# Seven turns of convolutions 2 and 4 with six plain products instead of five shared ones, a later wait for the shared bank, the first input by quadrants, and another order of the last 42 turns

## The chip, the cores and the metric

The kernel runs on all 8 cores of one Trainium2 chip. Each core takes one image of 16 channels and 512x512 pixels in float32, and no core needs another's data. The metric is the time on the device of the slowest core, in microseconds (us).

Each core has TensorE (PE, matrix products into the PSUM banks), VectorE (DVE), ScalarE (ACT) and GpSimd (POOL), and SyncE (SP), which here only issues transfers (DMAs). Each works through its own list of instructions in order and waits for the others by semaphores.

## What is computed

Six 3x3 convolutions with 16 channels in three residual blocks, and a bias that depends on the position of row and column:

```
for n in range(3):                       # blocks 0, 1, 2
    y = relu(conv3x3(x, w1[n]) + b1[n])  # convolutions 0, 2, 4
    x = conv3x3(y, w2[n]) + b2[n] + x    # convolutions 1, 3, 5
rel = tril(i - j); pos = max(rel.max(axis=-1), |L_multiplier * init_L|)
nd = log(|c * rel| + 1) / (log(|c * pos| + 1) + 1e-6)
h = relu(nd[..., None] * W1 + b1)        # 32 hidden values for each position
out = x + (h @ W2 + b2).transpose(2, 0, 1)
```

## The kernel before

**Tiles.** A level L is the input of convolution L (level 0 is x, convolution c writes level c+1). It is worked on in 32 steps k. Each step has two tiles of 128 partitions (four quadrants of 32: two image rows by 16 channels) and two strips of 514 columns: `near(L, k)`, and `far(L, k)`, the same rows shifted, so that near and far together hold the rows above and below. Two quadrants of `far(L, k)` are those of `near(L, k)`, and the other two are copied from `near(L, k + 1)`: `hand_on`, which POOL does in two copies (L447), or, in the turns under `FILLING` = 15, POOL one and ACT the other (L557). So convolution c can do step k only when convolution c-1 has done step k+1 and its tile has been handed on. For the last step the two quadrants were kept in DRAM from step 0 and come back by DMA (`complete_last`, L276).

**Turns.** 192 turns (6 convolutions by 32 steps) follow one another in one order for all engines, written out as digits: `FILL`, then the period "054321", then `DRAIN`. This text calls step k of convolution c "c.k". A turn writes one of three pairs of PSUM banks (`SUMS` = 3), so turn j waits in `wait_banks` until what turn j-3 left has been read.

**The products.** Convolutions 0, 1, 3 take three shifts by 8 products of 512 columns (L410). Convolution 5 takes 8 more ahead of them, for the position bias (`position`, L344), from `rows(k)`: 32 hidden values per position which ACT makes in four activations (`hidden_rows`, L517), in a buffer `hidden` or, for late odd steps, in `near0`. Convolutions 2 and 4 (`SHARED`) keep even and odd columns apart, so that one product serves both halves: five groups of 8 products of 256 columns instead of six. The third of the five goes into an extra bank, `shared`, and multiplies sums of neighbouring columns, which DVE (`near_sums`, L697) and POOL (`far_sums`, L437) make first. Afterwards ACT copies the shared bank out with the bias (`read_shared`, L528), DVE adds it to both halves (`add_shared`, L643), and ACT does the relu in place and writes the far tile (L538, L547). Every turn of convolution 2 or 4 waits at its beginning, in `wait_banks`, until the shared bank of the one before has been read.

**Other work.** After convolutions 0: ACT writes near and far with relu straight from PSUM (L543, L549). After 1, 3, 5: DVE adds the residual (L674) and copies the far tile (L687), which for level 4 ACT does (L590). `hidden_rows(0)` stands behind turn 4.0, and the rows of later steps behind a turn of convolution 5, one step ahead at first and two from step 27 on, with both 26 and 27 behind 5.25.

**The start.** SP loads `near(0, 0)` and `near(0, 1)` whole (L295, 514 KB each), and ACT its first weights (L570, 192 KB); both steps of x count on one semaphore, `x_first_in`, which PE, DVE, ACT and POOL wait for. Then come steps 2 and 3 (L262), `far(0, 3)`, weights and so on. `far(0, 0)` to `far(0, 2)` are put together on the core: DVE copies two quadrants of `near(0, k)` (L704, L710), POOL and ACT one each of `near(0, k + 1)` (L462/L468, L562/L568). Meanwhile PE runs 40 products on zeros (`WARMING` = 5 by 8, L422).

## Time and profile before

| what | value |
|---|---|
| time, median of 3 runs | 533.72 us (531.73 to 533.91) |
| time of the profiled execution | 533.01 us |
| its span on the slowest core (core 5) | 531.1 us |
| spans of the 8 cores | 526.8 to 531.1 us |
| busy in core 5: PE / POOL / ACT / DVE | 514.1 / 395.7 / 364.3 / 343.4 us |

The span is from the first to the last instruction of a core; the time of the execution is 1.9 us longer than the slowest core's span. In the rows below, a row of the timeline gives start, duration, engine, line, operation and tiles, the count of merged instructions, and in brackets how long the engine was idle before it and what ended that. The trace records each of these products twice, so 4 products are x8 or two rows x4. Products overlap, so a stall of PE is best read from the starts.

### The profile page before, as it was taken

What the parts mean: (1) busy time and instruction counts of PE and PEld (TensorE: products, weight loads), DVE (VectorE), ACT (ScalarE), POOL (GpSimd) and SP (SyncE); (2) the same over time, 40 slices, a digit from 0 to 9 for tenths busy, and PEclk for the clock granted to TensorE, in tenths of its full rate; (3) what the DMA queues carried; (4) which work ended last, traced back from release to release, by engine and by line L of the source; (5) the groups of instructions that cost most, each with busy time, mean ns of one, the idle gap of its engine ahead of it and who ended that gap; (6) DMA issues with size and microseconds to landing.
All of it is one profiled execution on the core that took longest, in us unless ns stands there. A gap on an engine that the chain in (4) does not pass through costs nothing. (4 is left out here: it accounts for less than half of the span.)

```text
span 531.1 us, 26314 instructions; the slowest of 8 cores (526.8 to 531.1 us)
## 1 busy us (share of the span) xinstructions
PE 514.1 (97%) x11920; PEld 310.1 (58%) x11920; DVE 343.4 (65%) x374; ACT 364.3 (69%) x434; POOL 395.7 (74%) x380
## 2 busy tenths in 40 slices
PE   6999999999999999999999999999999999999986
PEld 1345564444545555566666667777777777776543
DVE  2286776766766666676676677666676767866633
ACT  2667877676667667666766766676676676677672
POOL 2243497998788888888888888888888888886750
PEclk9898999999999999999999999999999999999989
DMA  7665532323133332323333232333211121111214
GB/s 216 203 210 172 172 93 92 121 84 98 73 117 123 123 121 82 107 70 111 123 121 121 83 109 70 107 123 122 81 45 43 42 63 43 44 64 62 61 49 175
DMA packets 16095, 54.99 MB, mean 104 GB/s; under 512 B 2192, under 2 KB 2960, under 8 KB 15984
## 3 DMA queue, kind: packets, MB, share of 16 engines
q1 hardware_dynamic: 15696, 52.85, 29.8%
q8 instruction: 94, 1.54, 1.2%
q10 hardware_dynamic: 288, 0.46, 0.4%
q14 instruction: 17, 0.14, 0.1%
HBM read 35.15 MB, written 18.16 MB: 100 GB/s over the span
## 5 line engine op out<-in xcount | busy, mean ns | idle before, releaser
L410 PE MATMUL ps<-near,w 64*32 64x256 f32 (+1 forms) x5144 | 472.7, 507 | 9.0 <-issue 3.6
L410 PE MATMUL ps<-far,w 64*32 64x256 f32 (+1 forms) x5144 | 470.2, 507 | 2.0 <-POOL far L447 1.3
L447 POOL COPY far<-near 32x1028 f32<-32x1028 f32 x299 | 320.7, 1073 | 99.1 <-ACT near L538 59.0
L410 PEld LDWEIGHTS ps<-near,w 64*32 64x32 f32 x5144 | 233.9, 107 | 101.8 <-issue 75.7
L410 PEld LDWEIGHTS ps<-far,w 64*32 64x32 f32 x5144 | 221.7, 106 | 93.8 <-issue 70.4
L538 ACT ACTIVATE near<-near 128x1024 f32<-128x1024 f32 x64 | 67.8, 1059 | 96.9 <-DVE near L643 96.9
L674 DVE SCALAR_TENSOR_TENSOR near<-ps,small_sb,far 128x512 f32<-128x512 f32 x128 | 93.1, 775 | 55.4 <-PE ps L410 55.3
L643 DVE TENSOR_TENSOR near<-ps,shared_sb 128x1024 f32<-128x1024 f32 x64 | 82.9, 1295 | 51.7 <-ACT shared_sb L528 32.7
L697 DVE TENSOR_REDUCE near_sums<-near 128x512 f32<-128x1024 f32 x64 | 80.0, 1250 | 6.8 <-DVE near L674 6.0
L674 DVE SCALAR_TENSOR_TENSOR far<-ps,final_bias,far 128x512 f32<-128x512 f32 (+1 forms) x66 | 45.4, 731 | 56.5 <-PE ps L410 56.5
L437 POOL TENSOR_TENSOR far_sums<-far 128x512 f32<-128x512 f32 x64 | 70.4, 1101 | 12.1 <-DMA far<-kept 1.9
L547 ACT ACTIVATE far<-near 128x1024 f32<-128x1024 f32 x64 | 67.8, 1060 | 2.3 <-PE ps L410 0.2
L517 ACT ACTIVATE hidden<-large_sb,small_sb 128x512 f32<-128x512 f32 (+56 forms) x116 | 66.6, 649 | 0.0
L528 ACT ACTIVATE shared_sb<-ps,small_sb 128x512 f32<-128x512 f32 x64 | 43.3, 677 | 10.7 <-PE ps L410 10.6
L543 ACT ACTIVATE near<-ps,small_sb 128x1024 f32<-128x1024 f32 x32 | 35.7, 1115 | 17.5 <-PE ps L410 15.9
L590 ACT ACTIVATE far<-near 128x1026 f32<-128x1026 f32 x32 | 33.9, 1058 | 16.1 <-DVE near L674 14.9
L410 PE MATMUL ps<-near_sums,w 64*32 64x256 f32 x512 | 44.5, 381 | 0.0
L410 PE MATMUL ps<-far_sums,w 64*32 64x256 f32 x512 | 44.1, 383 | 0.1
L687 DVE COPY far<-near 128x1026 f32<-128x1026 f32 x32 | 35.4, 1106 | 3.8
L549 ACT ACTIVATE far<-ps,small_sb 128x1024 f32<-128x1024 f32 x32 | 35.5, 1108 | 0.0
L344 PE MATMUL ps<-hidden,large_sb 64*32 64x512 f32 x464 | 33.5, 590 | 0.0
L410 PEld LDWEIGHTS ps<-near_sums,w 64*32 64x32 f32 x512 | 23.4, 107 | 2.9
(36 smaller groups left out, 86.0 us busy)
## 6 DMA issues: line engine op xcount, KB each, us to landing
near<-x SPq DMA_DIRECT2D x32, 514.0 KB, 4.8
out<-far SPq DMA_DIRECT2D x31, 514.0 KB, 3.6
far<-x SPq DMA_DIRECT2D x29, 514.0 KB, 3.6
far<-kept SPq DMA_DIRECT2D x10, 128.5 KB, 2.5
w<-weights SPq DMA_DIRECT2D x5, 192.0 KB, 7.6
kept<-near SPq DMA_DIRECT2D x14, 64.2 KB, 2.5
large_sb<-large SPq DMA_DIRECT2D x1, 527.0 KB, 6.9
kept<-near SPq DMA_DIRECT2D x3, 128.5 KB, 2.4
```

Source lines behind the costliest of these rows:

```text
L410: mm = pe.matmul(tile, w_sb[c][half(h), i, t, cut, :], src[half(h), f // 2, first:first + count], start=start and L < CONVS, stop=stop)
L437: return nc.gpsimd.tensor_tensor(to, both[:, :, 0, :], both[:, :, 1, :], ALU.add)
L447: nc.gpsimd.tensor_copy(out=far(L, k)[q, :, :], in_=near(L, k + 1)[q, :, :]).then_inc(quads_in(L, k), 16)
L517: made = nc.scalar.activation(rows(k)[:, f, 0:width], dist_sb[:, at:at + width], ACT.Relu, bias=b1, scale=row_sb[:, which:which + 1])
L528: nc.scalar.activation(shared_sb[:, n % 2, :, :], shared, ACT.Identity, bias=bias_sb[:, c:c + 1]).then_inc(shared_read, 1)
L538: nc.scalar.activation(to, to, ACT.Relu).then_inc(near_made[L], 1)
L543: nc.scalar.activation(to, sums(j), ACT.Relu, bias=bias_sb[:, c:c + 1]).then_inc(near_made[L], 1)
L547: nc.scalar.activation(far(L, k)[:, :, 1:COLS + 1], to, ACT.Copy).then_inc(far_made[L], 1)
L549: nc.scalar.activation(far(L, k)[:, :, 1:COLS + 1], sums(j), ACT.Relu, bias=bias_sb[:, c:c + 1]).then_inc(far_made[L], 1)
L643: nc.vector.tensor_tensor(by_parity(L, near(L, k)), sums_by_parity(j, c), both, ALU.add).then_inc(added[c], 1)
L674: made = nc.vector.scalar_tensor_tensor(out=compact[:, strip, :, :] if last else to[:, strip, :, at], in0=sums_by_parity(j + part, c)[:, s ...
L697: return nc.vector.tensor_reduce(to, src.rearrange("p s o n -> p s n o"), mybir.AxisListType.X, ALU.add)
```

## The change

Four edits, in one table of constants and the code that reads it.

1. **Seven plain turns.** 2.0, 2.1, 2.30, 4.1, 4.29, 4.30 and 4.31 (`PLAIN`) take six groups of 8 products of 256 columns, and neither sums nor shared bank: DVE's and POOL's sums, ACT's read and DVE's addition drop out, and ACT does relu with bias straight from PSUM into near and far, as for convolution 0.
2. **The shared bank is waited for later**, just ahead of the group that writes it (the third, as before, except in 2.6 the fourth and in 4.0 the first), and no more at the turn's beginning.
3. **The first input by quadrants.** `near(0, 0)` comes alone on its own semaphore. Steps 1 to 3 come as four DMAs of 32 partitions each: first the two quadrants that POOL and ACT copy into the far tile of the step before (`x_lead_in`), then the other two (`x_rest_in`).
4. **Order.** The last 42 turns are written out anew; a table (`HANDS`) says in which turns ACT or DVE takes one of the two copies of `hand_on`; ACT's copy is put behind the read of the shared bank of the next turn (`DEFER`); the position rows have a table of their own.

```diff
+SHARED_STEP = 2
+SHARED_AT = {(2, 6): 3, (4, 0): 0}
+PLAIN = ((2, 0), (2, 1), (2, 30), (4, 1), (4, 29), (4, 30), (4, 31))
+ROWS_LEAD = {0: 5, 30: 5, 29: 7}
+DEFER = True
+HANDS = {'ACT': (..., (1, 2), ..., (3, 28), (3, 30), (4, 1), (4, 23), (4, 24), (4, 28), (4, 30)),
+         'DVE': ((0, 5), (0, 11), (1, 9), (1, 10), (1, 30), (3, 7), (3, 27), (4, 31))}
-DRAIN = "453214532154232534345345445555"
+DRAIN = '054231054321543215432154325234345345454555'
+def rows_turn(m):
+    if m == 0:
+        return max(TURN[4, 0], TURN[5, 0] - ROWS_LEAD.get(0, 6))
+    return max(TURN[5, m - (2 if m > LATE else 1)], TURN[5, m] - ROWS_LEAD.get(m, 6))
+def shares(c, k):
+    return c in SHARED and (c, k) not in PLAIN
 ...
+            sp.dma_start(near(0, 0), x[0, 0]).then_inc(x_lead_in[0], 16)
+            for k in range(1, COPIED + 1):
+                for q in (quad(TURNED[0]), quad(2 + TURNED[0])):
+                    sp.dma_start(near(0, k)[q, :, :], x[k, 0, q]).then_inc(x_lead_in[k], 16)
+                for q in (quad(1 - TURNED[0]), quad(3 - TURNED[0])):
+                    sp.dma_start(near(0, k)[q, :, :], x[k, 0, q]).then_inc(x_rest_in[k], 16)
 ...
-                if c in SHARED and SHARED_TURNS[c, k] > 0:
-                    pe.wait_ge(shared_read, SHARED_TURNS[c, k])
 ...
+                if not shares(c, k):
+                    return [(0, PLANE, 0, PLANE, True, False), (1, 0, 0, PLANE, False, False), (2, PLANE + 1, 0, PLANE, False, True),
+                            (0, 0, PLANE, PLANE, True, False), (1, PLANE + 1, PLANE, PLANE, False, False), (2, 1, PLANE, PLANE, False, True)]
 ...
                         if step is None:
+                            if t == 0 and SHARED_TURNS[c, k] > 0:
+                                pe.wait_ge(shared_read, SHARED_TURNS[c, k])
 ...
             def first_far(k):
-                wait_x_near(pool, k + 1)
+                wait_x_lead(pool, k + 1)
 ...
             for j, (c, k) in enumerate(JOBS):          # ACT
+                if late_hands == (c, k):
+                    hand_on(c, k)
+                    late_hands = None
+                if shares(c, k):
+                    read_shared(c, k)
+                if late_hands is not None:
+                    hand_on(*late_hands)
+                    late_hands = None
                 if c % 2 == 0:
                     relu_level(j, c, k)
 ...
-                if c == 4 and k == 0:
-                    hidden_rows(0)
 ...
+                for m in ROWS_AT.get(j, ()):           # the steps m whose rows_turn(m) is j
+                    hidden_rows(m)
```

SP at the start, before: two whole steps of x, the small constants, two more steps, then the first far tile and weights.

```order
L295 DMA near0<-x 128x1028 x2
L296 DMA small_sb<-small 128x12
L262 DMA near0<-x 128x1028 x2
L265 DMA far0<-x 128x1028
L268 DMA w1<-weights 128x384
```

The same place now (L327 is step 0, L330 the two quadrants that are copied on, L332 the other two):

```order
L327 DMA near0<-x 128x1028
L330 DMA near0<-x 32x1028 x2
L332 DMA near0<-x 32x1028 x2
L334 DMA small_sb<-small 128x12
L330 DMA near0<-x 32x1028 x2
L332 DMA near0<-x 32x1028 x2
L330 DMA near0<-x 32x1028 x2
L332 DMA near0<-x 32x1028 x2
L300 DMA far0<-x 128x1028
```

Three of the four steps have become four DMAs each, nine more in all ahead of the far tile, with the same bytes.

PE in turn 2.0, before (ps is PSUM, w2 the weights of convolution 2; the group on the sums is the shared one):

```order
L410 MATMUL ps<-near2,w2 32x256 x4
L410 MATMUL ps<-far2,w2 32x256 x4
L410 MATMUL ps<-near2,w2 32x256 x4
L410 MATMUL ps<-far2,w2 32x256 x4
L410 MATMUL ps<-near_sums2,w2 32x256 x4
L410 MATMUL ps<-far_sums2,w2 32x256 x4
L410 MATMUL ps<-near2,w2 32x256 x4
L410 MATMUL ps<-far2,w2 32x256 x4
L410 MATMUL ps<-near2,w2 32x256 x4
L410 MATMUL ps<-far2,w2 32x256 x4
```

The same turn now:

```order
L447 MATMUL ps<-near2,w2 32x256 x4
L447 MATMUL ps<-far2,w2 32x256 x4
L447 MATMUL ps<-near2,w2 32x256 x4
L447 MATMUL ps<-far2,w2 32x256 x4
L447 MATMUL ps<-near2,w2 32x256 x4
L447 MATMUL ps<-far2,w2 32x256 x4
L447 MATMUL ps<-near2,w2 32x256 x4
L447 MATMUL ps<-far2,w2 32x256 x4
L447 MATMUL ps<-near2,w2 32x256 x4
L447 MATMUL ps<-far2,w2 32x256 x4
L447 MATMUL ps<-near2,w2 32x256 x4
L447 MATMUL ps<-far2,w2 32x256 x4
```

Five groups of 8 have become six, and none reads a sum.

ACT from the relu of 2.31 to the relu of 4.28, before (L517 into hidden are the rows of step 26, into near0 those of step 27; L590 is the far tile of level 4; L528 the read of the shared bank):

```order
L538 ACTIVATE near3<-near3 128x2x512
L547 ACTIVATE far3<-near3 128x2x512
L517 ACTIVATE hidden<-large_sb,small_sb 128x236
L517 ACTIVATE hidden<-large_sb,small_sb 128x234
L517 ACTIVATE hidden<-large_sb,small_sb 128x492
L517 ACTIVATE hidden<-large_sb,small_sb 128x490
L517 ACTIVATE near0<-large_sb,small_sb 128x512 x4
L590 ACTIVATE far4<-near4 128x2x513
L528 ACTIVATE shared_sb<-ps,small_sb 128x512
L538 ACTIVATE near5<-near5 128x2x512
L547 ACTIVATE far5<-near5 128x2x512
L590 ACTIVATE far4<-near4 128x2x513
```

The same place now (L544 was L517, L555 was L528, L563 and L573 were L538 and L547, L618 was L590; L583 is ACT's copy of `hand_on`):

```order
L563 ACTIVATE near3<-near3 128x2x512
L573 ACTIVATE far3<-near3 128x2x512
L618 ACTIVATE far4<-near4 128x2x513
L555 ACTIVATE shared_sb<-ps,small_sb 128x512
L563 ACTIVATE near5<-near5 128x2x512
L573 ACTIVATE far5<-near5 128x2x512
L544 ACTIVATE near0<-large_sb,small_sb 128x512 x4
L618 ACTIVATE far4<-near4 128x2x513
L555 ACTIVATE shared_sb<-ps,small_sb 128x512
L583 ACTIVATE far4<-near4 32x1028
L563 ACTIVATE near5<-near5 128x2x512
L573 ACTIVATE far5<-near5 128x2x512
```

The read of turn 4.27's shared bank now stands ahead of the rows of step 27, and the rows of step 26 have moved ahead of the relu of 2.31.

## Rows read from the trace of the kernel before

**Rows 1.** The page, core 5: busy us (share), instructions of each engine.

```profile
PE 514.1 (97%) x11920; PEld 310.1 (58%) x11920; DVE 343.4 (65%) x374; ACT 364.3 (69%) x434; POOL 395.7 (74%) x380
```

**Rows 2.** Span and mean granted clock of two of the cores.

```profile
core 0: 528.0 us, clock 0.996
core 5: 531.1 us, clock 0.986
```

**Rows 3.** Stretches of core 5: length, busy by engine, granted clock, DMA share, GB/s.

```profile
98.80:413.90 315.10, 315.10 (x7512) 194.55 (x7502) 212.28 (x224) 220.40 (x267) 265.60 (x248) 1.00 0.29 100
...
510.00:520.00 10.00, 10.00 (x192) 5.16 (x184) 2.90 (x5) 8.31 (x12) 4.14 (x4) 0.86 0.26 68
```

**Rows 4.** Timeline of PE, core 5: where turns 0.0, 1.4, 5.0, 3.24 and 5.31 begin.

```profile
10.40 0.63 PE L410 MATMUL ps<-near,w 64*32 64x512 f32 x4 [3.09 <-DMA near<-x]
...
54.43 0.64 PE L410 MATMUL ps<-near,w 64*32 64x512 f32 x4
...
98.80 0.61 PE L344 MATMUL ps<-hidden,large_sb 64*32 64x512 f32 x8
...
413.93 0.59 PE L410 MATMUL ps<-near,w 64*32 64x512 f32 x1
...
523.00 0.46 PE L344 MATMUL ps<-near,large_sb 64*32 64x256 f32 x8
```

**Rows 5.** The same view, the beginning of turn 2.1, one group of 8.

```profile
40.70 0.42 PE L410 MATMUL ps<-near,w 64*32 64x256 f32 x4 [2.03 <-ACT shared_sb L528]
...
41.13 0.42 PE L410 MATMUL ps<-near,w 64*32 64x256 f32 x4
```

**Rows 6.** DMAs of L295 (core 0, then core 5) and of L570, the weights (core 5).

```profile
DMA to landing us min/median/max: 4.7/5.9/7.2
...
L295 SPq DMA_DIRECT2D near<-x x2: 382/400/418, 0.7 to 1.2; - x2
...
DMA to landing us min/median/max: 6.3/7.7/9.1
...
DMA to landing us min/median/max: 6.9/6.9/6.9
```

**Rows 7.** Timeline of ACT, DVE and POOL, core 5: the first copies.

```profile
10.29 1.06 ACT L562 ACTIVATE far<-near 32x1028 f32<-32x1028 f32 x1 [7.60 <-DMA near<-x]
12.25 1.06 ACT L568 ACTIVATE far<-near 32x1028 f32<-32x1028 f32 x1 [0.91 <-DMA near<-x]
...
10.29 2.14 DVE L704 COPY far<-near 32x1028 f32<-32x1028 f32 x2 [8.88 <-DMA near<-x]
...
10.40 1.47 POOL L462 COPY far<-near 32x1028 f32<-32x1028 f32 x1 [9.18 <-DMA near<-x]
```

**Rows 8.** Timeline of PE, core 0: the first product of turn 0.0.

```profile
8.50 1.06 PE L410 MATMUL ps<-near,w 64*32 64x512 f32 x8 [0.61 <-DMA near<-x]
```

**Rows 9.** Timeline of ACT, core 5, turns 1.2 and 2.0.

```profile
37.59 2.14 ACT L557 ACTIVATE far<-near 32x1028 f32<-32x1028 f32 x2
39.75 0.69 ACT L528 ACTIVATE shared_sb<-ps,small_sb 128x512 f32<-128x512 f32 x1
```

**Rows 10.** Timeline of ACT and POOL, core 5, behind turn 4.0.

```profile
79.05 2.91 ACT L517 ACTIVATE hidden<-large_sb,small_sb 128x512 f32<-128x512 f32 x4
...
86.35 4.68 POOL L447 COPY far<-near 32x1028 f32<-32x1028 f32 x4 [2.60 <-ACT near L538]
```

**Rows 11.** Timeline of ACT and PE, core 5, the last turns.

```profile
483.75 2.92 ACT L517 ACTIVATE near<-large_sb,small_sb 128x512 f32<-128x512 f32 x4
...
505.73 2.46 ACT L517 ACTIVATE near<-large_sb,small_sb 128x248 f32<-128x248 f32 x4
...
508.86 0.42 PE L410 MATMUL ps<-near,w 64*32 64x256 f32 x4 [2.62 <-issue]
```

**Rows 12.** Groups of the page: busy us, mean ns of one, idle before them.

```profile
L643 DVE TENSOR_TENSOR near<-ps,shared_sb 128x1024 f32<-128x1024 f32 x64 | 82.9, 1295 | 51.7 <-ACT shared_sb L528 32.7
...
L543 ACT ACTIVATE near<-ps,small_sb 128x1024 f32<-128x1024 f32 x32 | 35.7, 1115 | 17.5 <-PE ps L410 15.9
```

More of the change, by code:

```diff
@@ L52 @@
 ACT_FAR = (4,)
[L55 to L56 removed]
+FILL = '000011012210321003210432104321054321054321054321045321'
+DRAIN = '054231054321543215432154325234345345454555'
 PERIOD = "054321"
@@ L87, in shared_hand @@
 def shared_hand(turn):
-    return turn < FILLING or turn >= DRAINING
+    return JOBS[turn] in HANDS['ACT'] or JOBS[turn] in HANDS['DVE']
 def parity(L, f):
@@ L142, in conv_kernel @@
         x_far_in = [sem(f"x_far_in{i}") for i in range(FAR[0])]
-        x_first_in = [sem(f"x_first_in{part}") for part in range(SPLIT)]
-        x_first_copied = [sem(f"x_first_copied{part}") for part in range(SPLIT)]
+        x_lead_in = [sem(f"x_lead_in{k}") for k in range(COPIED + 1)]
+        x_rest_in = [None] + [sem(f"x_rest_in{k}") for k in range(1, COPIED + 1)]
         zeros_made, padded = sem("zeros_made"), sem("padded")
@@ L367, in wait_banks @@
                     before, at = JOBS[j - SUMS]
-                    if before in SHARED:
-                        pe.wait_ge(added[before], at + 1)
+                    if shares(before, at):
+                        pe.wait_ge(added[before], shared_upto(before, at))
                     else:
@@ L423, in _ @@
             pe.wait_ge(padded, 1)
-            for part in range(SPLIT):
-                conv(0, 0, 0, part * COLS // SPLIT, (part + 1) * COLS // SPLIT)
             for j, (c, k) in enumerate(JOBS[:-1]):
-                if j > 0:
-                    conv(j, c, k)
+                conv(j, c, k)
             for part in range(PARTS):
@@ L477, in _ @@
             quads_before = sums_before = None
-            for part in range(SPLIT):
-                first_part(part)
-            for k in range(1, COPIED):
+            for k in range(COPIED):
                 first_far(k)
@@ L557, in hand_on @@
                 nc.scalar.activation(far(L, k)[q, :, :], near(L, k + 1)[q, :, :], ACT.Copy).then_inc(quads_in(L, k), 16)
-            def first_part(part):
-                act.wait_ge(x_first_in[part], 32)
-                q, cols = quad(2 + TURNED[0]), first_columns(part)
-                nc.scalar.activation(far(0, 0)[q, :, cols], near(0, 1)[q, :, cols], ACT.Copy).then_inc(x_first_copied[part], 1)
             def first_far(k):
-                wait_x_near(act, k + 1)
+                wait_x_lead(act, k + 1)
                 q = quad(2 + TURNED[0])
@@ L572, in _ @@
             nc.scalar.activation(magnitude[:, 3:4], hidden[:, 0, 0:1], ACT.Ln, bias=1.0)
-            for part in range(SPLIT):
-                first_part(part)
-            for k in range(1, COPIED):
+            for k in range(COPIED):
                 first_far(k)
@@ L712, in _ @@
             nc.vector.memset(hidden[:, 0, :], 0.0).then_inc(zeros_made, 1)
-            for part in range(SPLIT):
-                first_part(part)
-            for k in range(1, COPIED):
+            for k in range(COPIED):
                 first_far(k)
@@ L723, in _ @@
                     residual_level(j, c, k)
-                elif c in SHARED:
+                elif shares(c, k):
                     add_shared(j, c, k)
+                if c + 1 < CONVS and k > 0 and (c, k) in HANDS['DVE']:
+                    hand_on(c + 1, k - 1)
                 if c == 2 and k == PREPARE[0]:
```

128 lines of the change are left out of this document (61 added, 67 removed).

## The prediction, written before the changed kernel ran

> **What bounds the kernel now.** I read the page first: PE is busy 97% of the span [rows 1], so what can be won is PE's idle time and its time at the low clock. Then the cores: the span of the slowest, core 5, is 531.1 us, that of core 0 is 528.0 [rows 2]. Then PE's timeline, for the starts of turns, because products overlap and a stall inside a turn shows only there. A group of 8 products of 256 columns takes 0.43 us [rows 5], so one of 512 columns takes 0.86. A turn of convolutions 0, 1, 3 is then 2.57 us, of convolution 5 3.43, a shared turn (five groups) 2.16, a plain one (six) 2.59. The 122 turns from 98.80 to 413.93 [rows 4] are 60 x 2.573 + 21 x 3.432 + 41 x 2.158 = 315.0 us, and PE took 315.1 at the full clock [rows 3]: the middle loses nothing, and its order stays. What is lost stands at the ends of core 5:
>
> - 10.40 to 54.43 [rows 4], the first 14 turns: 44.0 us, own work 11 x 2.573 + 3 x 2.158 = 34.8, lost 9.2;
> - 54.43 to 98.80: 44.4, own work of 12 turns at 2.573 and 5 at 2.158 41.7, lost 2.7;
> - 413.93 to 523.00: 109.1, own work of 13 turns at 2.573, 10 at 3.432 and 15 at 2.158, 100.1, lost 8.9;
> - before 10.40 PE waits 3.1 for x [rows 4], and behind 523.00 come 8.1 us of last products, last addition and last store, which nothing here touches.
>
> **The start.** Now near(0, 0) and near(0, 1) count together. Core 5: issued at 0.7, near(0, 0) landed 6.3 later, at 7.0; near(0, 1), issued at 1.2, at 10.3; the weights, issued at 0.8, at 7.7 [rows 6]. The products on zeros ended at 10.40 - 3.09 = 7.3 [rows 4]. So the first near product can go at 7.7 instead of 10.4. The far product needs two quadrants from near(0, 0), which DVE copies in 2.14 [rows 7] from 7.0 on, done at 9.1, and two of near(0, 1). These come first of four; I put their landing halfway between the weights and the whole of near(0, 1), at 9.0 (an estimate; its bounds are 7.7 and 10.3). ACT's copy takes 1.06, POOL's 1.47 beside DVE's [rows 7], so about 10.2. The far group of 0.43 and the four behind it end turn 0.0 at 10.2 + 5 x 0.43 = 12.35. Behind it nothing is late: near(0, 2) lands at 12.25 [rows 7] and is wanted by DVE and PE in turn 0.2, at 14.9; step 3 comes 2 us later and is wanted at 17.5. The nine further DMAs cost SP about 9 x 0.4 = 3.6 us of issue [rows 6], under transfers that are the bound there.
>
> The Trainium skill (DMA: Bandwidth & Descriptors, Rules for kernel authors) speaks against this edit: many small transfers should be made one large one, and two transfers to disjoint partition halves serialize. What it says of serializing I use, for the lead quadrants can be early only if the others wait behind them. What it says of small transfers becomes the last rival below. The trace agrees with neither yet: it has no x in pieces.
>
> Behind that, up to turn 1.4, come 13 turns of 34.8 - 2.57 = 32.2, plus 2 x 0.43 for plain 2.0 and 2.1. What is left of stalls: 0.44 ahead of turn 0.4, since the relu of 0.3 finds its buffer only when 1.0 is done and takes 2 x 1.1 [rows 12] and 0.4 of starting up, more than turn 1.1's 2.57; and 0.4 in turn 2.1, where copies of 1.06 follow the addition of turn 1.2. The stall of 2.03 [rows 5] goes: ACT had a relu and two copies of 2.14 to do before it read the shared bank at 39.75 [rows 9], and now nobody needs that read. DVE loses two sums, too, and is earlier with step 1 of level 2. The low clock behind that stall goes with it. So turn 1.4 begins at 12.35 + 32.2 + 0.9 + 0.8 = 46.3 instead of 54.4: **8.1 us gained**.
>
> Core 0 had its two steps at 0.7 + 4.7 = 5.4 and 1.2 + 7.2 = 8.4 [rows 6]; its zeros end at 8.50 - 0.61 = 7.9 [rows 8]. Its far group now can go at 6.9 + 1.5 = 8.4 instead of 8.4 + 2.1 = 10.5: 2.1 gained, where core 5 also had a time at the low clock, after its longer idle. The two come out within a microsecond of each other, about 514.5 and 515.3.
>
> **From 54 to 99.** The position rows of step 0 keep ACT 2.91 us [rows 10] just when it should read turn 2.4's bank; DVE's addition, PE's bank, and POOL, which waits 2.60 for that relu [rows 10], are all late, and I put 2.2 of the lost 2.7 down to it. They now stand behind turn 4.1, which is plain: no read and no addition (0.69 and 1.3 [rows 9, 12]) are before its relu. Behind the rows wait ACT's copy for 5.0, the far tile of 4.3 and the read of 2.5, 1.06 + 1.06 + 0.69 us; then DVE adds 1.3, just in time for the bank of turn 5.0 (I get 0.15 us to spare). I give it 0.4, and 0.43 for plain 4.1: 41.7 + 0.4 + 0.5 + 0.4 = 43.0, **1.4 gained**. With the cover gone entirely it would be 0.4 to 2 us more.
>
> **The last turns.** PE's own work becomes 100.1 + 4 x 0.43 = 101.9. If nothing stalled, 5.31 would begin at 515.8. Before, the rows of steps 26 and 27 stand between ACT's relu of 2.31 and the read of 4.27 (step 27 alone 2.92), and those of step 29 (2.46) ahead of the read of 4.30, for which PE stood idle 2.62 [rows 11] and ran at the low clock afterwards (0.86 granted [rows 3]). Now 4.29 to 4.31 have no read, and 5.28 stands between 4.30 and 4.31.
>
> What is late next is ACT itself. Turn 4.27 begins, without loss, at 481.4 and its products end at 483.6; ACT reads its bank by 485.1, DVE has added by 486.4, the relu's two passes end at 488.5. From there ACT is never idle: rows of 27 2.9, far tile 1.06, read 0.7, copy 1.07 (beside the addition of 4.28, 1.3), relu 2.1, copy 1.07, rows of 28 2.45, far tile 1.06, relu of 4.29 2.2, rows of 29 2.46, relu of 4.30 2.2, copy 1.07, rows of 30 2.45, relu of 4.31 2.2, rows of 31 2.5, with 0.2 for rounding: 27.7, so 516.2 [rows 9, 11, 12]. PE reaches 5.31 at 515.8 plus what I find of stalls, 0.5 in 3.30 and 0.2 in 4.28 for POOL's copies and 0.2 for the far tile of 5.31 from DRAM: 516.7. The two tie. **6.3 gained**.
>
> The later wait for the shared bank I count at nothing: in the middle PE never waited, and at the ends the reads are done by then (4.27 at 485.1, and 4.28 begins at 486.7). Below nothing is excluded, since it only moves a wait behind two groups.
>
> The plain relu writes near and far through a pattern of two halves, which no row shows. Bounds: 1.06, as a pass from one tile to the other, and 1.3, DVE's addition, which writes in two halves [rows 12]. I take 1.1, since it is the same activation from PSUM [rows 12]; at 1.3 the six late passes add 1.2 us to ACT's chain, and the range holds that.
>
> **The sum.** 8.1 + 1.4 + 6.3 = 15.8, so 531.1 - 15.8 = 515.3 for core 5. Its near group ends at 8.1 and its far group starts at 10.2: 2.1 us idle. Idle 2.03 before turn 2.1 was followed by a time at the low clock, and what I see of such times costs 1.7 a piece. I count half of it, 0.9: 516.2. The profiled time is 533.01 for 531.1, 1.9 more: 518.1. The median shown is 0.7 above the profiled execution: **518.8 us**.
>
> **Rivals.**
>
> - ACT is the bound at the end. For it: the chain has no slack, and every late read or addition feeds it. Against: its pieces are all measured but one. With 1.2 for the passes and one fall of the clock, 1.7: 521.7; with a second 524.
> - The lead quadrants land no earlier than the whole. The far group then goes at 10.3 + 1.5 = 11.8, 1.6 later, and the low clock is certain (another 0.8): 521.2. For it: 16 engines serve all DMAs at once. Against: the two DMAs of x, issued 0.4 apart, landed 3.3 apart [rows 6].
> - Better than forecast: clock stays up and the stalls that I found do not come: 515.3 - 1.7 + 2.6 = 516.2, or somewhat less.
> - Slower than before: each small DMA costs its own latency instead of its share of the bandwidth. Steps 1 to 3 are 12 pieces. In flight, 514 KB take 12.25 - 10.29 = 1.96 [rows 7], 0.5 a piece. PE wants step 3 at 17.5, so the gain is used up when it lands some 15 us later, at 32.5: (32.5 - 7.0) / 12 = 2.1 us a piece. At 2.5 a piece it is at 37 and the kernel at 518.8 + 19.5 = 538. The skill's page gives each DMA a fixed part of about 2.0 us, which would be near that if the parts did not overlap. Against: the same two DMAs of x, which did overlap.
>
> **Chances.** The forecast 0.62 (516.2 to 520.5), ACT's chain 0.18, the lead quadrants 0.10, better 0.07, slower 0.02, and 0.01 for no change that a measurement of this kernel could tell (0.5%, 2.7 us). The range 516.0 to 523.0 leaves out the second fall of the clock, the slow case and a bit below. Faster 0.97, same 0.01, slower 0.02.
>
> **What would show it.** The first product of turn 0.0 at 7.7 to 8 and turn 0.1 by 12.5 in all cores. No wait of PE for L528's successor. ACT without idle time from 488 on, and 5.31 beginning at 516.7 minus the 9.5 gained before it, about 507. Six groups in seven turns: PE with 3.0 us more work. Wrong is the forecast if a new wait of over 1.5 us stands in the last 20 turns, if the middle gets stalls, or if a plain relu pass takes over 1.3.

## The result, and the profile after

The changed kernel takes 526.14 us (median of 4 runs, 523.97 to 527.3), the kernel before 532.73 beside it (4 runs, 531.73 to 533.91). The ratio is 0.9869, with a 95% interval of 0.9848 to 0.9889: faster, by 6.6 us or 1.3%, where 518.8 had been forecast with a range of 516.0 to 523.0. The direction was right; the gain is less than half of the forecast one. In some executions of these kernels two or more cores run at a granted clock of 0.95 or less from start to end, which lengthens them by some 20 us and more: medians and ranges below are of all executions, ratios and gains of the others alone.

Read first, as before, the spans of the cores. Two of them in the changed kernel's profiled execution (523.97 us):

```profile
core 5: 517.9 us, clock 0.998
core 6: 522.2 us, clock 0.993
```

The slowest core is 6.0 us longer than the 516.2 at which the sum arrived. The page's first rows do not say where: PE is 98% busy, with 112 recorded products more, as the six groups in seven turns want [rows 1].

```profile
PE 512.2 (98%) x12032; PEld 386.2 (74%) x12032; DVE 333.1 (64%) x368; ACT 369.8 (71%) x435; POOL 373.8 (72%) x357
```

So I laid the starts of turns of the two kernels side by side, each as the mean of the eight cores (worked out from PE's records):

```
                     turn 0.0  0.1   2.0   2.1   1.4   5.0   3.24  5.31
before                  9.2  13.9  32.7  37.5  51.0  95.4 410.6 519.7
changed                 8.0  11.4  30.3  32.9  50.2  92.8 408.1 511.7
gained so far           1.2   2.5   2.4   4.6   0.8   2.6   2.5   8.0
```

In the changed order 2.26 and 3.24 have changed places, so the column 3.24 of the changed kernel is the start of 2.26, the turn that now stands there, with the same turns ahead of it; "from 3.24" means this place from here on.

The start gains 2.5 us, the shared bank's wait goes and makes it 4.6, and then, between the beginnings of turns 2.1 and 1.4, 3.8 us are given back. The end brings the rest. The forecast was for the slowest core: 1.4 at 46.3 instead of 54.4, 8.1 us gained and never lost again. From slowest to slowest core it is 54.4 to 52.4, 2.0 us; the mean of 50.2 is 3.9 behind the forecast start.

PE's timeline shows the place. The slowest core, inside plain turn 2.1 (the idle time ahead of a row stands in brackets):

```profile
34.24 0.40 PE L447 MATMUL ps<-far,w 64*32 64x256 f32 x4
34.27 0.38 PE L447 MATMUL ps<-near,w 64*32 64x256 f32 x2
38.39 0.64 PE L447 MATMUL ps<-near,w 64*32 64x256 f32 x2 [3.74 <-issue]
38.40 0.66 PE L447 MATMUL ps<-far,w 64*32 64x256 f32 x4
```

PE stands still for 3.74 us in the middle of a turn whose operands it is already reading, and the releaser is "issue": the profile shows nothing that ended the wait. All eight cores do it (2.2 to 3.7 us), and in all eight it comes behind exactly 597 recorded products, the 37th of turn 2.1. The windows of the same core show what surrounds it (columns as in [rows 3]):

```profile
28.00:33.00 5.00, 5.00 (x151) 2.87 (x136) 2.15 (x4) 4.64 (x5) 2.92 (x3) 1.00 0.95 261
33.00:36.00 3.00, 1.59 (x42) 0.51 (x31) 1.25 (x1) 2.37 (x3) 0.51 (x1) 1.00 0.97 308
36.00:39.00 3.00, 0.61 (x16) 0.45 (x23) 1.24 (x5) 0.00 (x0) 0.00 (x0) 0.63 0.96 321
39.00:42.00 3.00, 3.00 (x68) 1.83 (x59) 0.00 (x0) 0.00 (x0) 0.00 (x0) 0.50 0.40 149
42.00:46.00 4.00, 4.00 (x72) 2.08 (x61) 0.44 (x1) 3.86 (x5) 1.04 (x1) 0.80 0.03 8
```

Two things stand here. The DMA engines are 95 to 97% busy up to the stop (column before the last). And after it PE runs at a granted clock of 0.63, 0.50 and 0.80, that is partly at the lower of its two levels. Turn 2.1 is 6.1 us longer than its own work here (3.1 to 5.5 in the other cores), 2.3 more than the stop, and the turn behind it 0.9. But the clock fell in four cores only (0, 3, 4 and 6). Core 7 stood still for 3.26 us, longer than core 3 with 2.16, and kept its clock:

```profile
36.00:39.00 3.00, 1.25 (x48) 1.08 (x55) 1.24 (x5) 0.00 (x0) 0.00 (x0) 1.00 0.99 302
39.00:42.00 3.00, 3.00 (x77) 1.93 (x65) 0.00 (x0) 2.23 (x2) 0.78 (x1) 1.00 0.85 316
```

What decides between them is open.

### The profile page after: what moved, and what is told of

The parts are those of the page before. It is cut to its first block, busy times and chain, and to the rows that moved or that the text cites. A ratio compares the mean times of both kernels' runs of the same rounds, so it can differ in the third digit from the quotient of the medians.

```text
span 522.2 us, 26570 instructions; the slowest of 8 cores (517.9 to 522.2 us)
## 1 busy us (share of the span) xinstructions
PE 512.2 (98%) x12032; PEld 386.2 (74%) x12032; DVE 333.1 (64%) x368; ACT 369.8 (71%) x435; POOL 373.8 (72%) x357
## 3 DMA queue, kind: packets, MB, share of 16 engines
q8 instruction: 95, 1.56, 1.2%
## 4 chain that ended last, share of the span: by engine, by line
PE 89%; ACT 5%; DMA 2%; issue 2%; DVE 1%; POOL 0%; SPq 0%; DVEq 0%; ACTq 0%; POOLq 0%
PE ps L447 85%; PE ps L380 4%; DMA near<-x 1%; ACT near L544 1%; ACT hidden L544 1%; ACT far L575 1%; ACT near L568 1%; DMA far<-kept 1%; ACT far L618 1%; DVE near L700 1%; DVE near L669 0%; ACT near L563 0%; POOL far L481 0%; ACT shared_sb L555 0%; POOL far L497 0%
## 5 line engine op out<-in xcount | busy, mean ns | idle before, releaser
L447 PE MATMUL ps<-near,w 64*32 64x512 f32 (+1 forms) x5256 | 479.7, 501 | 3.7 <-issue 3.7
L447 PE MATMUL ps<-far,w 64*32 64x512 f32 (+1 forms) x5256 | 473.5, 502 | 0.9 <-POOL far L497 0.3
L481 POOL COPY far<-near 32x1028 f32<-32x1028 f32 x283 | 307.1, 1086 | 114.4 <-ACT near L563 61.8
L447 PEld LDWEIGHTS ps<-near,w 64*32 64x32 f32 x5256 | 268.0, 107 | 65.2 <-issue 21.3
L447 PEld LDWEIGHTS ps<-far,w 64*32 64x32 f32 x5256 | 253.3, 106 | 52.8 <-issue 14.6
L563 ACT ACTIVATE near<-near 128x1024 f32<-128x1024 f32 x57 | 60.4, 1060 | 85.8 <-DVE near L669 85.8
L669 DVE TENSOR_TENSOR near<-ps,shared_sb 128x1024 f32<-128x1024 f32 x57 | 74.7, 1311 | 47.4 <-ACT shared_sb L555 31.8
L723 DVE TENSOR_REDUCE near_sums<-near 128x512 f32<-128x1024 f32 x57 | 71.3, 1251 | 6.2 <-DVE near L700 5.5
L471 POOL TENSOR_TENSOR far_sums<-far 128x512 f32<-128x512 f32 x57 | 62.6, 1098 | 13.4 <-ACT far L583 3.6
L544 ACT ACTIVATE hidden<-large_sb,small_sb 128x512 f32<-128x512 f32 (+56 forms) x116 | 66.8, 656 | 0.1
L573 ACT ACTIVATE far<-near 128x1024 f32<-128x1024 f32 x57 | 60.5, 1061 | 1.8
L568 ACT ACTIVATE near<-ps,small_sb 128x1024 f32<-128x1024 f32 x39 | 44.9, 1151 | 19.5 <-PE ps L447 19.2
L555 ACT ACTIVATE shared_sb<-ps,small_sb 128x512 f32<-128x512 f32 x57 | 38.8, 680 | 10.5 <-PE ps L447 10.5
L575 ACT ACTIVATE far<-ps,small_sb 128x1024 f32<-128x1024 f32 x39 | 44.9, 1150 | 0.0
L618 ACT ACTIVATE far<-near 128x1026 f32<-128x1026 f32 x32 | 33.8, 1058 | 12.6 <-DVE near L700 12.5
L713 DVE COPY far<-near 128x1026 f32<-128x1026 f32 x32 | 37.3, 1167 | 3.8
```

Source lines behind the costliest of these rows:

```text
L447: mm = pe.matmul(tile, w_sb[c][half(h), i, t, cut, :], src[half(h), f // 2, first:first + count], start=start and L < CONVS, stop=stop)
L471: return nc.gpsimd.tensor_tensor(to, both[:, :, 0, :], both[:, :, 1, :], ALU.add)
L481: nc.gpsimd.tensor_copy(out=far(L, k)[q, :, :], in_=near(L, k + 1)[q, :, :]).then_inc(quads_in(L, k), 16)
L544: made = nc.scalar.activation(rows(k)[:, f, 0:width], dist_sb[:, at:at + width], ACT.Relu, bias=b1, scale=row_sb[:, which:which + 1])
L563: nc.scalar.activation(to, to, ACT.Relu).then_inc(near_made[L], 1)
L568: nc.scalar.activation(columns_of(c, near(L, k)), sums_of(j, c), ACT.Relu, bias=bias_sb[:, c:c + 1]).then_inc(near_made[L], 1)
```

## What it could be

One hint is in the page's list of DMA queues:

```profile
q1 hardware_dynamic: 15840, 52.85, 31.0%
q8 instruction: 95, 1.56, 1.2%
```

PE has 24,064 recorded instructions; 1.56 MB over them is 65 bytes each, so queue 8 brings PE's code, in 95 packets of 16 KB, some 256 instructions or 127 recorded products with their weight loads apiece. The Trainium skill (Runtime: NRT & Kernel Launch, Instruction fetch mechanics) has the same: code comes in blocks of 16 KiB, 256 instructions, while the engine executes. It calls the cost of crossing into the next block mostly hidden; the 3.74 us above say otherwise for this stretch.

In the trace, the packet ahead of the stop runs from 36.20 to 37.18 us in core 6 (the profile of the queues over 29 to 36 us holds none of queue 8; over 36 to 37.5 it holds one), and PE goes on at 38.39. In each core PE starts 1.2 to 1.5 us behind the end of that packet.

The label "issue" alone says nothing of code. The same profile has stops under it at product 368, the beginning of turn 0.4, up to 0.79 us here and 2.71 in the first run below. They are waits for a PSUM bank: ACT's relu of turn 0.3 is late, as it waits for a copy of its tile to DRAM, and PE goes on when ACT has read the bank (core 4 of that run):

```profile
24.96 1.11 ACT L568 ACTIVATE near<-ps,small_sb 128x1024 f32<-128x1024 f32 x1 [4.52 <-DMA kept<-near]
25.98 1.11 ACT L575 ACTIVATE far<-ps,small_sb 128x1024 f32<-128x1024 f32 x1
27.18 0.63 PE L447 MATMUL ps<-near,w 64*32 64x512 f32 x4 [2.71 <-issue]
```

Theories: **1**, the stop is for code, and **1a** the packet is late because data fill the DMA engines, or **1b** because it is asked for late. **2**, something in plain turn 2.1 itself.

## The experiments

All are edits of the changed kernel unless said otherwise; a ratio is to the kernel before, on the same chip.

**Less data, first try.** `large_sb` later, and with it its preparation:

```diff
-PREPARE = (1, 0)
+PREPARE = (3, 2)
-                elif c == 1 and k == 1:
+                elif c == 1 and k == 4:
                     sp.dma_start(large_sb[:, :], large)...
```

> The changed kernel with one edit: the 527 KB of constants are loaded three turns of convolution 1 later, and prepared in turns 2.3 and 3.2 instead of 2.1 and 3.0. In the changed kernel all eight cores stop for 2.3 to 3.7 us in the middle of turn 2.1, after the same product, with nothing to wait for in the program; they go on 1.2 to 1.5 us after a 16 KB packet of queue 8 (instructions) has ended. Theory code: PE waits for its next block of instructions, whose transfer starts 3 to 6 us late because the data transfers issued by then, 2.6 MB with these 527 KB among them, lie ahead of it. Then this edit brings the packet forward by about the 2 us that 527 KB take at 250 GB/s, the stop shrinks to 0.5 to 2 us, the low clock behind it mostly goes, and the kernel is 2 to 4 us faster than the changed one, about 522 to 524 (before 532.7). Rival, fixed: the block comes a fixed time after it is asked for, whatever else is moved; then the stop stays at 2.3 us or more and the time within 1 us of the changed kernel (526). Rival, data: PE waits for a tile that a copy or a load is late with; then the stop moves or stays but not with the packet.

Measured 528.09 us (ratio 0.9886, 0.9709 to 1.0063). The stop stayed in every core, at product 597, 0.7 to 3.7 us. The 0.5 MB made no difference that shows: the DMA engines stayed as full (0.95 and 0.94 of core 6 from 28 to 33 and to 36 us, against 0.95 and 0.97); I take it that the transfers queued behind moved up. This one neither supports 1a nor refutes it.

**Turns 2.0 and 2.1 shared again** (five groups instead of six):

```diff
-PLAIN = ((2, 0), (2, 1), (2, 30), (4, 1), ...
+PLAIN = ((2, 30), (4, 1), ...
```

> The changed kernel with turns 2.0 and 2.1 shared again, five plain turns left. A shared turn has 80 recorded products in 2.16 us, a plain one 96 in 2.59, the same 37 per us, so PE eats its instructions at the same pace. Theory code: PE stops after the same number of products (597 recorded), now 16 products further on in turn 2.1, and the stop ends with the same packet; the two plain turns then brought nothing here and this kernel is within 1.5 us of the changed one (525 to 527.5). Rival, plain turns: the two plain turns are what gains between 10 and 54 us, as predicted (3 us); then it is 2.5 to 4 us slower than the changed kernel, 528.5 to 530, with a wait for the read of the shared bank of 1 to 2 us in turn 2.1.

523.64 us (ratio 0.9801, 0.9709 to 0.9893). The two plain turns bring nothing that these runs show. A wait of 0.7 to 1.8 us comes up at product 552. It is not PE's old wait for the shared bank, as the expectation has it, but one for the far tile of turn 2.1, the ninth product of that turn: ACT copies that tile only behind its read of the shared bank (or POOL is late with its part). The stop behind product 597 is still there, 0.7 to 2.4 us in seven cores and 0.2 in the eighth, now behind the 53rd product of turn 2.1, as 16 products are gone from turn 2.0. Core 0 of this kernel shows both:

```profile
35.67 0.42 PE L447 MATMUL ps<-far,w 64*32 64x256 f32 x4 [1.79 <-ACT far L583]
...
38.29 0.40 PE L447 MATMUL ps<-near,w 64*32 64x256 f32 x2 [0.72 <-issue]
```

Where the wait for the tile is longest, 1.8 us in two cores, the stop is 0.7 and 0.2; where it is 0.7 to 0.9, the stop is 0.8 to 2.4: while PE waits for an operand, the packet arrives.

**The old end** with the new start, and **the start alone** (the kernel before, with x by quadrants and nothing else):

```diff
-PLAIN = ((2, 0), (2, 1), (2, 30), (4, 1), (4, 29), (4, 30), (4, 31))
+PLAIN = ((2, 0), (2, 1), (4, 1))
-DRAIN = '054231054321543215432154325234345345454555'
+DRAIN = '453214532154232534345345445555'
 ...                       # and hand_on copies and position rows of the last turns as before
```

> The changed kernel with its last turns as before: the old order, 2.30 and 4.29 to 4.31 shared, the position rows of steps from 22 on and the copies of hand-on where they stood before. The prediction put 6.3 us on this part. In the changed kernel's trace 3.24 to 5.31 take 103.4 us, before 109.1. Theory prediction: 5 to 6.5 us slower than the changed kernel, 531 to 532.5. Rival: part of what the end gains comes from something else (clock, state of the tiles when it begins), then under 4 us.

> The kernel before with the third edit alone: first input by quadrants. Prediction: the start gains 2.1 us in cores such as core 0 and 4 and more in the slow ones. Theory code: PE comes to the same block of instructions earlier, while the data transfers are as many, so it stops in turn 2.1 for this block as well as for the shared bank's read, and 1 to 3 us of the gain are given back: 530 to 532 (before 532.7). Rival, all kept: 528 to 529.5.

534.26 us (ratio 1.001, 0.9961 to 1.0059) and 532.4 (0.9965, 0.992 to 1.0009). By the ratios the new end is worth some 7.5 us, give or take 3. The traces say 5.5: from 3.24 to 5.31 it is 109.1 before, 103.6 in the changed kernel, as means of the cores. In the run with the old end it is 110.6, and its stop behind product 597 is longer too (1.8 to 4.9), so that run overstates the end. The new start by itself is worth some 2 us by its ratio, but the interval does not exclude that it gains nothing. In the start alone turn 0.1 begins 2.3 us earlier, at 11.6 on average, and turn 1.4 1.9 us earlier; but seven cores stop 0.3 to 2.0 us behind product 597, where the kernel before had only its wait for the shared bank [rows 5]. Core 2 of it:

```profile
35.12 0.42 PE L408 MATMUL ps<-near,w 64*32 64x256 f32 x4 [1.61 <-ACT shared_sb L516]
38.10 0.40 PE L408 MATMUL ps<-near,w 64*32 64x256 f32 x2 [1.07 <-issue]
```

The wait for the bank was hiding the wait for the packet: the packet was next in line.

**Another 32 products away.** Three rounds of products on zeros at the start instead of five (`WARMING = 3`), which moves every turn 32 recorded products forward in the code.

> The changed kernel with 3 turns of products of zeros at the start instead of 5, so 32 recorded products fewer stand ahead of every turn. Theory 1 (the stop in turn 2.1 is a stop for instructions: TensorE has used up what code had arrived and waits for the 16 KB code packet): the stop stays at recorded product 597 counted from the first, which is now the 101st rather than the 69th of turns 2.1 and what follows it, so it falls at or just behind the end of turn 2.1, and is again 2 to 4 us in every core. Theory 2 (something in turn 2.1 itself stops it, whatever its place in the program): the stop is again behind the 69th product of turn 2.1, now recorded product 565. Time within 2 us of the changed kernel (524 to 527.5) by either.

The stop stayed behind product 597, in seven of eight cores. In turn 2.1 that is now the 69th product instead of the 37th (the places within the turn in the expectation are 32 too high; its 597 and 565 are right). Core 0:

```profile
37.33 0.40 PE L447 MATMUL ps<-near,w 64*32 64x256 f32 x2 [2.36 <-issue]
```

That ends theory 2: the place is fixed in the code, not in the turn. (Its only execution took 548.44 us and is not compared.) This run also had stops behind products 217, 343 and 470 in single cores: 126 or 127 apart, one packet each.

**A quarter of the data** in four loads of input between 26 and 32 us, so that 1.5 MB are left out, and later rows are computed on old data:

```diff
+                    if k < 3:
+                        load_quarter(far(0, k + FAR[0]), ...)
```

> The changed kernel, but four loads of input (far slabs of turns 5, 6, 7 and near slab 8, issued between 26 and 32 us) bring a quarter of their partitions, so 1.5 MB of the data that stood ahead of or beside the late code packet is left out (and the later rows are computed on old data). Theory 1a (the code packet is late because the 16 DMA engines are filled with data, 0.92 to 1.02 busy from 8 to 40 us): the packet that started at 34.0 to 36.2 us now starts before 34 in most cores, and the stop at recorded product 597 shrinks from 2.2-3.8 us to under 1 us. Theory 1b (the packet is late because it is asked for late, after a fixed number of instructions, whatever the data): packet and stop stay as they are, 34 to 36 us and 2 to 4 us. Theory 2 (turn 2.1 itself): the stop stays too.

The stop is gone in two cores and is 0.5 to 2.3 us in the others (mean of the eight 0.8 against 2.7); the packet starts at 32.6 to 34.1 in seven cores, against 34.0 to 36.2. The one execution took 525.8 us. That speaks for 1a.

**A wide turn between the two narrow ones**, plain and with turns 2.0 and 2.1 shared:

```diff
-FILL = '000011012210321003210432...
+FILL = '000011012120321003210432...
```

> The changed kernel with turns 2.1 and 1.3 exchanged, so that a wide turn (some 5.1 us for 96 recorded products, against 2.6 for 96 narrow ones) lies between the two narrow plain turns 2.0 and 2.1. Theory 1 (code): the stop is again at recorded product 597, now inside turn 1.3, which reaches it 1.8 us later than the narrow turn did, so the stop is shorter by about 1.8 us (0.5 to 2 us are left) and the kernel faster by that: 523 to 525.5. Theory 2 (turn 2.1 itself): the stop moves with turn 2.1, behind recorded product 597, and keeps its 2 to 4 us: 525 to 527.5.

> As the run before, and turns 2.0 and 2.1 in the four shared products again. Theory 1 (code): these have 16 recorded products fewer each, and a wide turn between them, so recorded product 597 is reached latest of all kernels, and the stop there is under 1 us. The read of the shared bank can no longer hold turn 2.1 either, as a turn of 5.1 us lies between. 521 to 523.5, the fastest so far. Rival: what is won at the stop is lost again at turn 1.4, whose operands come later than it is reached: 523 to 525.

531.65 us (ratio 0.9937, 0.9906 to 0.9968) and 529.02 (0.9907, 0.9862 to 0.9951), where I had expected both faster than the changed kernel: the first is slower than it, the second cannot be told from it by the intervals. The stop was again behind product 597, in the first inside turn 1.3, but hardly shorter (1.6 to 3.8 us; 1.7 to 3.3 in seven cores of the second). My sum was wrong: a wide turn has 48 recorded products in 2.57 us, not 96 in 5.1, so product 597 is reached only some 1 us later, and the packet started later, too (34.5 to 37.3). And a real wait came up behind the moved turns, in core 0 of the first:

```profile
48.16 0.63 PE L447 MATMUL ps<-far,w 64*32 64x512 f32 x4 [2.23 <-ACT far L583]
```

This order of turns had its own price. I dropped it and moved transfers.

**Transfers put off.** Far slabs 6 and 7, near slab 8, w for convolution 4 and `large_sb` (2.2 MB) behind the kept copies of level 3, and the preparation of `large_sb` two turns later:

```diff
-PREPARE = (1, 0)
+PREPARE = (3, 2)
+                if (c, k) == (2, 0):
+                    for m in (1, 2):
+                        ...
+                        load_far(m + FAR[0])
+                    ...
+                    load_near(4 + NEAR[0])
+                    load_weights(4)
+                    sp.dma_start(large_sb[:, :], large).then_inc(large_in, 16)
```

> The changed kernel with five transfers (far slabs 6 and 7, near slab 8, the weights of convolution 4, large_sb: 2.2 MB) issued behind the copies kept of layer 3, at 34 to 35 us instead of 26 to 32, and the first preparation of the tail put off by two turns. All data come and the whole result is computed. Theory 1a (the code packet is late behind data): from 27 to 34 us the DMA engines have room, the packet starts at 32 to 34 us instead of 34 to 36, the stop at recorded product 597 shrinks from 2.2-3.8 us to 0-1.5 us as in the run with less data, and the kernel gains 1.5 to 3 us on the changed one: 523 to 525. Theory 1b (asked for late): no change, 525 to 527.5. A rival for the gain: the put-off transfers are late for turn 1.4 or 0.6 and the wait only moves there: 525 to 527.5, with a new wait on a transfer.

> The put-off transfers together with turns 2.0 and 2.1 in the four shared products again. Theory 1a: the run with the shared turns alone (523.6) still had 0.7 to 2.5 us of stop at product 597; 0 to 1 us of it are left, and the time is 521.5 to 523.5, the fastest of all. If the stop does not shrink, 523 to 524.5.

> The changed kernel once more, unaltered, on the same chip as the two runs beside it, so that they can be compared directly: 525 to 527, with its stop of 2 to 4 us at recorded product 597 in every core.

523.94 us (ratio 0.9817, 0.9757 to 0.9877) and, with shared turns 2.0 and 2.1, 523.63 (0.9837, 0.9795 to 0.9879), beside 526.98 (0.9888, 0.983 to 0.9947) for the changed kernel once more. The stop behind 597 is gone in all eight cores of both. The windows of core 6 with transfers put off (plain turns) are to be read against the DMA shares of 0.95 and 0.97 above:

```profile
30.00:34.00 4.00, 3.80 (x136) 2.64 (x128) 3.17 (x4) 3.21 (x4) 1.71 (x2) 1.00 0.00 0
42.00:50.00 8.00, 8.00 (x197) 5.21 (x189) 6.80 (x10) 4.62 (x6) 2.48 (x3) 1.00 0.99 318
```

The engines rest from 30 to 34 us, and the clock stays at 1.00. The packets of the eight cores: us from the crossing of a block boundary, at the 470th and at the 597th product, to the start of the next packet (worked out from the traces):

```
product reached     470                597
before              2.0 to 4.2         -0.2 to 1.9
changed             4.0 to 5.9         1.6 to 3.7
a quarter of data   1.2 to 4.3         0.6 to 2.0
put off             -0.1 to 1.7        0.3 to 1.0
```

With the transfers put off, the DMA engines are idle (0.00 in the first window of core 6) or emptying (up to 0.6 busy in the 2 us around the 470th product, worked out from the traces), and the packet starts within 1.7 us of that boundary, in four cores within 0.2. In the changed kernel they are 0.77 to 1.00 busy there, and it starts 4 to 6 us behind it. It then takes about 1 us, and PE goes on at least 1.2 later. A block of narrow products lasts 3.4 us (127 at 96 in 2.59 us), one of wide ones twice that (48 in 2.57). In core 6 PE was at product 470 at 30.3 and done with 597 at 34.65, 4.3 us later; the packet started 5.9 behind the boundary: 5.9 + 1.0 + 1.2 - 4.3 = 3.8, the stop of 3.74. With 4.0 it would be 1.9, and the shortest was 2.2. With the same instructions in the same order the packet came up to 6 us earlier once other data were out of its way: 1b is out.

From turn 2.1 to 1.4 this saves 3.2 us (14.1 against 17.3 as the mean of the cores), and turn 1.4 begins at 47.4 on average, 1.1 behind the forecast's 46.3. But 2.1 us come back between turns 1.4 and 5.0: 44.7 against 42.6. The put-off data fill the DMA engines from 42 to 50 us (the second window), and new stops appear behind products 851, 977 and 1104, 126 or 127 apart. Core 0:

```profile
47.35 0.41 PE L454 MATMUL ps<-near,w 64*32 64x256 f32 x3 [1.55 <-issue]
```

**The rest spread further.** `large_sb` and the weights of convolutions 4 and 5 over turns 1.3 to 1.5, the preparation at turns 2.4 and 3.3:

```diff
-PREPARE = (3, 2)
+PREPARE = (4, 3)
-                elif c == 1 and k == 3:
-                    load_weights(k + 2)
+                elif c == 1 and k in (3, 4):
+                    load_weights(k + 1)
+                elif c == 1 and k == 5:
+                    sp.dma_start(large_sb[:, :], large).then_inc(large_in, 16)
```

> As the run with transfers put off, but large_sb and the weights of convolutions 4 and 5 (0.9 MB) come still later, spread over turns 1.3 to 1.5, with the first preparation of the tail at turns 2.4 and 3.3. The input slabs come as in that run. Theory 1 (the small stops at recorded products 851, 977 and 1104 wait for code packets behind data again): with 0.7 MB less between 45 and 53 us these stops, together 1.5 to 4 us in most cores there, fall to under 1.5 us, and the time to 522 to 523.5 against 523.9. Theory 2 (they wait for the put-off slabs): they stay as they are, 523.5 to 524.5.

> The same with turns 2.0 and 2.1 shared. Theory 1: the stop at product 1103 (0.4 to 2.4 us) shrinks by half, the wait of turn 2.1 for the shared bank (0.7 to 1.9 us at product 552) stays: 522 to 523.5. Theory 2: 523 to 524.5 as before. Against the run beside it, it shows what plain turns 2.0 and 2.1 are worth once no code stop falls in them: 0.5 to 1 us if the wait at 552 is the whole difference.

Behind 977 and 1104 the plain version no longer stops, and behind 851 only 0.3 to 1.0 us in four cores: that fits stops for code behind data, though other things changed with it. No execution of either kernel can be compared (558.44 and 560.11 us); and the later preparation cost a wait of its own, 2.5 to 5.1 us ahead of turn 5.0:

```profile
96.36 1.11 PE L387 MATMUL ps<-hidden,large_sb 64*32 64x512 f32 x8 [4.83 <-DVE near L676]
```

DVE scales `large_sb` first (5.2 us for which ACT waits), then is late with its addition. With the preparation moved back to (3, 2) and `large_sb` at turn 1.4:

> As the run with transfers put off, with the weights of convolution 4 at turn 1.3, large_sb at turn 1.4 and the weights of convolution 5 at turn 1.5, and the preparation at turns 2.3 and 3.2 as there. Theory 1 (small stops at products 851, 977, 1104 are for code behind data): they fall to under 1.5 us together in each core, no 5 us wait at turn 0.10, and 522 to 523.5. Theory 2 (the time follows something else, such as the low clock of the start): 523.5 to 525.

> The same with turns 2.0 and 2.1 shared: 522 to 524 by theory 1; the wait for the shared bank at product 552 (0.7 to 1.9 us) stays, so 0 to 1 us slower than the run beside it.

526.04 us (ratio 0.988, 0.9823 to 0.9938) and 525.32 (0.9863, 0.9819 to 0.9907): no gain over the simpler putting off. The stops under "issue" from 28 to 66 us sum to 1.4 us a core against 1.6 there and 2.7 in the changed kernel; two cores still have over 1.5 us behind 851, 977 and 1104, against the expectation, so spreading is not shown to help. Turns 1.4 and 5.0 begin 2.0 and 0.7 us earlier than in the changed kernel; but in two of the cores of the profiled execution the middle took 5 to 6 us longer, and the slowest core decides. Two cores of the changed kernel's second profile do the same, by 2.1 and 3.2 us. Why the middle of single cores does that is open.

**The best version.** The kernels with transfers put off (523.94, 523.63) and the one with shared turns (523.64) have the lowest medians. Of their 12 executions 11 lie from 521.91 to 525.18 (one is 625.1); of the eight of the changed kernel six lie above 525.18. The gain on it is then some 2.5 us, though the intervals of the ratios overlap; which of the three is best cannot be told from these runs.

## Why the prediction was wrong, step by step

The forecast for the slowest core was a span of 516.2, measured 522.2. By stretches of core 6: turn 1.4 begins at 52.4 instead of 46.3 (+6.1); from there to 5.0 42.5 us, forecast 43.0 (-0.5); the middle 315.4 (+0.3); from 3.24 to 5.31 103.5, forecast 102.8 (+0.6); the tail behind 5.31 +0.4; and the 0.9 that I had added for low clock drops out, as it is in the first term. Unrounded, that sums to the 6.0. The median stands 2.2 us above the profiled execution, where I had put 0.7: another 1.5. The slowest cores of the other executions have spans of 523.9 to 525.5.

- **The start: the step that failed.** "Behind that, up to turn 1.4, come 13 turns of 34.8 - 2.57 = 32.2 [...] The stall of 2.03 [rows 5] goes [...] The low clock behind that stall goes with it." I asked of each stall which *operand* is late next and found none. What was next was PE's own code. The 2.0 us wait [rows 5] had let the packet arrive; without it, and with turn 2.1 reached 4.6 us earlier while the same data were in flight, a stop of 2.2 to 3.7 us took its place, and in four cores a time at the low clock behind it. Forecast for the slowest core 8.1 us gained; measured 2.0 from the slowest core before to the slowest after, 0.8 as the mean of the cores. Up to turn 2.1 the forecast held: from 12.35 its own terms give 33.4 for the start of 2.1, and core 6 has 32.7.
- The first products were right: near at 7.7, measured 8.05; far at 10.2, measured 9.44; turn 0.1 at 12.35, measured 10.9 to 12.5 over the cores, 11.6 in this one. The far group came 0.8 us earlier than my estimate, within its bounds:

```profile
8.05 1.04 PE L447 MATMUL ps<-near,w 64*32 64x512 f32 x8
9.44 0.63 PE L447 MATMUL ps<-far,w 64*32 64x512 f32 x4 [0.35 <-POOL far L497]
```

- The slower rival fell: of the pieces of x, the six of L330 (core 6) landed 4.9 to 6.5 us after issue, single pieces issued 0.4 us apart, so their fixed parts overlap. What the Trainium skill (DMA: Bandwidth & Descriptors, Rules for kernel authors) says against small transfers does not show at this place.
- **54 to 99 us** held: 1.4 forecast, 1.8 measured as the mean (44.4 to 42.6).
- **The last turns** held in their sum: 103.5 from 3.24 to 5.31 against 102.8, with losses at 3.30 (0.8 to 1.65 us by core; forecast 0.5) and 4.28 (0.4; forecast 0.2), and no wait for the shared bank. ACT's chain ran in the order laid out, from the rows of step 27 to those of step 31 in 28.2 us (485.1 to 513.3) against 27.7, and ended as forecast with PE's 5.31 (513.7), without the wait of 2.62 [rows 11]:

```profile
488.86 0.66 ACT L555 ACTIVATE shared_sb<-ps,small_sb 128x512 f32<-128x512 f32 x1
...
502.08 1.50 ACT L568 ACTIVATE near<-ps,small_sb 128x1024 f32<-128x1024 f32 x1
503.25 1.67 ACT L575 ACTIVATE far<-ps,small_sb 128x1024 f32<-128x1024 f32 x1
...
508.43 1.34 ACT L568 ACTIVATE near<-ps,small_sb 128x1024 f32<-128x1024 f32 x1
509.66 1.27 ACT L575 ACTIVATE far<-ps,small_sb 128x1024 f32<-128x1024 f32 x1
510.82 2.48 ACT L544 ACTIVATE near<-large_sb,small_sb 128x256 f32<-128x256 f32 x4
```

- The plain relu pass was mis-sized. It was taken at 1.1 with bounds 1.06 and 1.3, and a pass over 1.3 was named as a sign of a wrong forecast. The six late passes of core 6 took 1.23 to 1.67 us, 1.41 on average, and 1.24 to 1.48 on average in the other cores. As the passes of a pair overlap, the three pairs made ACT's chain 0.9 us longer. The page's row hides it, since 32 of its 39 passes are those of convolution 0, at 1.11:

```profile
L568 ACT ACTIVATE near<-ps,small_sb 128x1024 f32<-128x1024 f32 x39 | 44.9, 1151 | 19.5 <-PE ps L447 19.2
```

- The low clock: I counted it behind PE's idle 2.1 us at 8 to 10 us. In core 6 PE was idle there for 0.35 us only, and the clock fell behind the stop.
- Turn 0.4: forecast to lose 0.44 for a buffer that turn 1.0 frees; the turn ahead of it took 0.2 to 1.4 us more than its work, and where it was most, in core 2, ACT's relu waited 2.65 us for the copy of its tile to DRAM.
- Two small slips in the sums: a second fall of the clock in the first rival gives 523.4, not 524; and the chain counts ACT's copy of 1.07 where DVE's addition of 1.3 beside it ends later (ACT idle 0.31 there).

The range failed since every case in it moved one of the terms that I had priced by operands; none was a resource that the kernel before showed only behind a wait. It could have been seen there: in the trace of before the same packet started up to 4.2 us behind its boundary, and in one core PE reached the next boundary 0.5 us behind the packet's end. Removing 2 us ahead of it could only be partly kept.

## What to carry to other kernels

When a wait goes, ask what became ready *during* it, and count the engine's own instructions among that: for an engine with thousands of short instructions, look up the packets of its code queue and how far behind a block boundary they start. Where short products stand in a row while the DMA engines are full, put off the transfers that no early turn needs: here that took away the stop and gained some 2.5 us, where two plain turns gained nothing that shows. They can make the same stop where they land. "Issue" alone does not tell a stall for code from a wait for a bank; that it stays at one instruction number when the program ahead of it is shortened does.

## What the runs showed that I had not expected

- PE can stop for code in straight-line work, 2 to 4 us at a time (up to 4.9 in the run with the old end), under "issue" in the profile, always 126 or 127 recorded products apart (217, 343, 470, 597, 724, 851, 977, 1104).
- A 16 KB code packet starts 0 to 1.7 us behind its boundary with idle or emptying DMA engines and 4.0 to 5.9 with nearly full ones; PE goes on 1.2 to 1.5 us behind its end.
- Such a stop can cost nearly twice its length: in core 6 3.74 us of standing, and 3.3 us more in turns 2.1 and 1.3, at a granted clock of 0.50 to 0.80. In the four cores whose clock fell these two turns lost 1.8 to 2.1 times the stop, in the four whose clock stayed at 1.00 1.2 to 1.3 times.
